# Edge layer: the sum of gathered rows and node rows moves from VectorE into TensorE's turning step

## The chip, the cores and the metric

One core of one Trainium2 chip runs the whole program in one launch. The metric is the device time in microseconds. The kernel before was timed three times: 14959.76, 14921.5 and 14954.75 us, median 14954.75 us.

## What is computed

A graph of 12,500 nodes with 64 features and 400,000 edges sorted by destination passes through four layers, each with a layer norm and a ReLU ahead of it and added onto x. The change touches the first layer alone, the edge layer:

```
edge_features = concatenate([x_i, x_j - x_i])        # x_i = h[dst], x_j = h[src]
h = relu(edge_features @ W1 + b1)
edge_messages = h @ W2 + b2
out = segment_max(edge_messages, dst)
```

The first product splits into a part that depends on the destination alone (table a, with the bias) and a part that depends on the source alone (table b). For an edge it remains to add a row of each, take the ReLU, multiply by W2 and take the running maximum over the edges of one destination.

## The kernel before, in words

Node tables a and b are made first. Then the edge layer walks over 125 blocks of 3,200 edges: each of the 128 partitions (lanes) owns 3,125 edges, and a block is 25 of them in every lane (`K = 25`), so a block's rows are a tile of 128 x 25 x 64 fp32. Five such tiles lie in a ring (`R = 5`). A hardware loop has five blocks in its body and 25 turns.

For block b two tiles are brought in. `ring[:, r]` takes the rows of table b: GpSimd gathers them by 25 indirect transfers (`gather_slot`), several blocks ahead. `fill[:, r]` takes the rows of table a, which stand only at the first edge of each destination; VectorE spreads them with five `copy_predicated` (`fill_steps`). `open_slot` (L1498 on) then does two things on VectorE for the block that comes next: it makes `ckey` (L1507), and it adds `fill` onto `ring` (L1509), after which it posts `summed0`.

TensorE has one queue, written out by hand in `body0`. For each block it multiplies the keys with `ckey` (L2015 to L2017: three fp32 products, two of which accumulate in one place), waits for `summed0`, and turns the first eight columns (`turn`, L2005). Four turns make up the block: 25 columns go in groups of 8, 8, 8 and 1 (`MAXQ`), two columns at a time, so a turn has four pairs, the last one single column: 13 transposes. ScalarE copies each turned group out of PSUM with the ReLU (L1835), and TensorE multiplies it by the block diagonal `w_diag` (L2030, fp32). VectorE takes the maxima from PSUM (`max_steps`, L1476 and L1489).

Between these steps the same queue carries a second job that prepares the sums of later layers: counts of edges per source. VectorE makes one-hot matrices (L712), TensorE multiplies them in bf16 (L1975; into `mixed` for a histogram of 25 products, then into three banks for eight groups of 16 products), ScalarE writes the counts out as bytes (L1819). VectorE makes a group's one-hots as soon as the products that read the buffer before are done, and TensorE writes a bank as soon as ScalarE has emptied it.

TensorE's order within a block is: keys; turn 0; histogram in two parts; then for q = 0 to 3: turn q+1, product q, and one or two groups of counts. VectorE's order is: one-hots of the histogram with the spreading of the next block's `fill` in between; one-hots of the eight count groups with the maxima in between; `open_slot` of the next block. The transfers (SP's loads of `fill`, indices and keys, ScalarE's stores of counts and of the finished rows) wait on VectorE's `filled0` and `scanned` and on arrivals.

Of the kernel before, what the change touches and what calls it, by code (L numbers as in the profile page):

```python
# [15 lines left out]
P = 128  # L16
# [44 lines left out]
def build(nc, x, src, dst, edge_weight, l0_w1, l0_b1, l0_w2, l0_b2, l1_w, l1_b,  # L61
          l2_w1, l2_b1, l2_w2, l2_b2, l3_ws, l3_bs, l3_wn, l3_bn, out):
    f32, bf16, i32, u8 = mybir.dt.float32, mybir.dt.bfloat16, mybir.dt.int32, mybir.dt.uint8
    ALU, ACT, AX = mybir.AluOpType, mybir.ActivationFunctionType, mybir.AxisListType
# [5 lines left out]
    with ctx:  # L70
        def sb(name, shape, dt=f32):
            return ctx.enter_context(nc.sbuf_tensor(name, shape, dt))
# [6 lines left out]
        def sem(name):  # L79

            if name not in sems:
                sems[name] = ctx.enter_context(nc.semaphore(name))
            return sems[name]
# [39 lines left out]
        ring = RF[:, 0:half].rearrange("p (r k f) -> p r k f", r=R, k=K)  # L123
        fill = RF[:, half:2 * half].rearrange("p (r k f) -> p r k f", r=R, k=K)
# [20 lines left out]
        ident = sb("ident", [P, P])  # L145
# [62 lines left out]
        tp = [front[:, k * 512:(k + 1) * 512] for k in range(2)]  # L208
# [14 lines left out]
        flat = lambda a: a.rearrange("p a b -> p (a b)")  # L223
# [94 lines left out]
        def wait(e, name, n):  # L318

            if not (isinstance(n, int) and n <= 0):  # L320
                e.wait_ge(sem(name), n)

        def gate(e):

            e.sem_inc(sem("gate_" + e.engine.name), 1)
# [654 lines left out]
        def pairs(cols):  # L980
            return [cols[a:a + 2] for a in range(0, len(cols), 2)]
# [244 lines left out]
        def _(e):  # L1226
# [41 lines left out]
            loop_chain = Chain(e, "v_loop")  # L1268
# [176 lines left out]
            def settle(chain):  # L1445
                e.wait_ge(sem(chain.name), chain.n)
                chain.clear()
# [52 lines left out]
            def open_slot(b, r, i):  # L1500

                settle(fill_chain)
                e.sem_inc(sem("filled0"), 1)
                wait(e, f"moved{r}", i * (16 * K) + 16 * K)
                wait(e, "keys_turned", b)
                gate(e)
                e.tensor_scalar(ckey[:, :], rel[:, r, :], lane[:, 0:1], None, ALU.is_equal)\  # L1507
                    .then_inc(sem("keyed"), 1)
                loop_chain(e.tensor_tensor(ring[:, r, :, :], ring[:, r, :, :], fill[:, r, :, :], ALU.add))  # L1509
                loop_chain.clear()  # L1510
                e.sem_inc(sem("summed0"), 1)

# [17 lines left out]
            def slot0(b, r, i, nb, nr, ni):  # L1530

                filling = iter(())
                loop_chain(e.tensor_copy(lane_keys[:, :, :, :], qr[:, :, bass.ds(b * K, K)].unsqueeze(3)
                                         .broadcast_to([P, 2, K, 2])))
                if nb is not None:
                    masks_of(nb, nr)
                    filling = fill_steps(nb, nr, ni)
                for h in range(2):
                    for _ in hist_batch(b, h):
                        several(filling, 1)  # L1540
                lane_counts(b, 0)
                for _ in count_batch(b, r, 0):
                    several(filling, 1)
                lane_counts(b, 1)
                taking = max_steps(b, r)
                for v in range(1, VB):
                    for _ in count_batch(b, r, v):
                        several(taking, 1)
                several(taking, K)
                settle(max_chain)  # L1550
                e.sem_inc(sem("scanned"), 1)
                several(filling, K)
                if nb is not None:
                    open_slot(nb, nr, ni)
# [12 lines left out]
            masks_of(0, 0)  # L1567
            several(fill_steps(0, 0, 0), K)
            open_slot(0, 0, 0)
            body0(0)  # L1570
            with e.Fori(1, ITERS - 1) as i:
# [374 lines left out]
        def _(e):  # L1946
            e.wait_ge(sem("const"), 1)
            e.wait_ge(sem("checked"), 1)
            for c in range(2):
                last = e.matmul(pb[0:1, 0:1], bad[:, c:c + 1], ones[:, 0:1], start=c == 0, stop=c == 1)  # L1950
# [9 lines left out]
            for g in range(NGROUPS // 2):  # L1960
                e.wait_ge(sem("rows_vector"), g + 1)
                for k in range(2 * NT):
                    last = e.matmul(pa[:, :], mark_u[:, k // 2, :, k % 2], mark_v[:, k // 2, :, k % 2], start=g + k == 0,
                                    stop=g == NGROUPS // 2 - 1 and k == 2 * NT - 1, skip_group_check=True)
# [34 lines left out]
            def turn(b, r, q):  # L1999

                wait(e, "copied0", b * NQ + q)
                gate(e)
                for k, c in enumerate(pairs(MAXQ[q])):
                    m = len(c) * D
                    last = e.transpose(tp[0][0:m, k * P:(k + 1) * P],  # L2005
                                       ring[:, r, c[0]:c[-1] + 1, :], ident[:, :])
                last.then_inc(sem("turned0"), 1)

            def body0(i):
                for r in range(R):  # L2010
                    b = i * R + r
                    wait(e, "keyed", b + 1)
                    wait(e, "keys_copied", b)
                    gate(e)
                    e.matmul(kp[:, 0:P], crow[:, r, 0:CH], ckey[:, :], start=True, stop=False)  # L2015
                    e.matmul(kp[:, 0:P], ones[0:1, :], less[0:1, r, :], start=False, stop=True)
                    e.matmul(kp[:, P:2 * P], crow[:, r, CH:2 * CH], ckey[:, :], start=True, stop=True)\  # L2017
                        .then_inc(sem("keys_turned"), 1)
                    wait(e, "summed0", b + 1)
                    turn(b, r, 0)  # L2020
                    hist_counts(b, 0)
                    hist_counts(b, 1)
                    for q, cols in enumerate(MAXQ):
                        if q + 1 < NQ:
                            turn(b, r, q + 1)
                        wait(e, "copied0", b * NQ + (q + 1))
                        wait(e, "taken0", b * NQ + (q - 1))
                        for k, c in enumerate(pairs(cols)):
                            m = len(c) * D
                            last = e.matmul(om[q % 2][:, k * P:k * P + m], hT[0:m, q % 2, k * P:(k + 1) * P],  # L2030
                                            w_diag[0:m, 0:m], start=True, stop=True)
                        last.then_inc(sem("products0"), 1)
                        for v in range(max(2 * q - 1, 0), min(2 * q + 1, VB)):
                            block_counts(b, v)
                    for v in range(2 * NQ - 1, VB):
                        block_counts(b, v)
# [9 lines left out]
            for a in range(2):  # L2046
                last = e.transpose(pa[:, a * D:(a + 1) * D], w_lastT[:, a, :], ident[0:D, 0:D])
# [54 lines left out]
```

## Time and profile before

| what | value |
|---|---|
| time, median of three | 14954.75 us |
| the profiled execution | 14950.95 us, of which the span from the first to the last instruction is 14949.1 us |
| TensorE busy (matmul) | 6873.4 us, 46% |
| VectorE busy | 9004.9 us, 60% |
| GpSimd busy | 7922.6 us, 53% |
| ScalarE busy | 5243.9 us, 35% |
| granted TensorE clock, mean | 0.687 |

The edge layer is the stretch from about 0.6 to 5.9 ms. A share of busy time is an average over stages with different limits; what the change does is read from this stretch. In the profile PE is a matmul of TensorE and PEld a load of its stationary operand, DVE is VectorE, ACT is ScalarE, POOL is GpSimd. A tile's rows are `out<-in`. Idle time in brackets is the engine's wait ahead of a row, with what ended it; "issue" is a wait whose end the profile puts down to nothing, "remote" one that ended with a semaphore of unknown origin.

### The profile page before, as it was taken

What the parts mean: (1) busy time and instruction counts of PE and PEld (TensorE: products, weight loads), DVE (VectorE), ACT (ScalarE), POOL (GpSimd) and SP (SyncE); (2) the same over time, 40 slices, a digit from 0 to 9 for tenths busy, and PEclk for the clock granted to TensorE, in tenths of its full rate; (3) what the DMA queues carried; (4) which work ended last, traced back from release to release, by engine and by line L of the source; (5) the groups of instructions that cost most, each with busy time, mean ns of one, the idle gap of its engine ahead of it and who ended that gap; (6) DMA issues with size and microseconds to landing.
All of it is one profiled execution on the core that took longest, in us unless ns stands there. A gap on an engine that the chain in (4) does not pass through costs nothing.

```text
span 14949.1 us, 211103 instructions
## 1 busy us (share of the span) xinstructions
PE 6873.4 (46%) x65666; PEld 4758.9 (32%) x65666; DVE 9004.9 (60%) x11945; ACT 5243.9 (35%) x6955; POOL 7922.6 (53%) x7085
## 2 busy tenths in 40 slices
PE   2155555555555555499799999710000000000055
PEld 1144444444444444255455555400000000000054
DVE  5277777777777777544544344365666666655576
ACT  0133333433443334477677677510000000000000
POOL 4666666666666664311011111367777777777700
PEclk9866666666666666799899899755555555555588
DMA  6444444444444433366466466322222222222197
GB/s 245 180 137 138 130 131 135 126 137 137 133 129 137 138 125 127 111 203 205 137 204 204 148 205 204 121 65 59 58 61 58 61 61 61 61 59 59 47 308 261
DMA packets 1622957, 1983.16 MB, mean 133 GB/s; under 512 B 513957, under 2 KB 1419270, under 8 KB 1617497
## 3 DMA queue, kind: packets, MB, share of 16 engines
q1 hardware_dynamic: 1302057, 1257.39, 28.5%
q10 hardware_dynamic: 94032, 435.46, 7.1%
q0 software_dynamic: 226176, 281.93, 6.9%
q8 instruction: 331, 5.42, 0.1%
q14 instruction: 361, 2.96, 0.1%
HBM read 1171.70 MB, written 816.17 MB: 133 GB/s over the span
## 4 chain that ended last, share of the span: by engine, by line
issue 36%; PE 32%; DVE 22%; another core or an unknown queue 4%; DMA 3%; ACT 2%; ACTq 1%; DVEq 1%; POOL 0%; SPq 0%; POOLq 0%
PE front L796 13%; PE front L802 7%; DVE HM L712 5%; PE bk L1975 4%; DMA sums<-RF 2%; PE front L1975 2%; PE front L2030 2%; DVE stat_tmp L1738 2%; DVE RF L1462 1%; DVE RF L1509 1%; DVE HM L1736 1%; DVE atbase L1737 1%; PE front L404 1%; DVE RF L1717 1%
## 5 line engine op out<-in xcount | busy, mean ns | idle before, releaser
L659 POOL DMA_INDIRECT RF<-tab_edge_b,idx x3125 | 3538.4, 1132 | 1893.5 <-issue 975.3
L1212 POOL DMA_INDIRECT records<-RF,idx x3125 | 3386.8, 1084 | 1085.2 <-issue 1084.9
L712 DVE TENSOR_TENSOR HM<-iota_b,eqw 128x2048 bf16<-128x2048 bf16 x2000 | 2194.3, 1097 | 1182.2 <-PE bk L1975 548.2
L2074 PE MATMUL bk<-RF 128*128 128x64 bf16 x5280 | 188.1, 197 | 4564.2 <-DVE RF L712 4547.9
L896 POOL DMA_INDIRECT agg<-RF,lastT x372 | 528.2, 1420 | 2899.0 <-ACT RF L835 2808.1
L796 PE MATMUL front<-HM,RF 128*64 128x512 bf16 x12276 | 2003.7, 379 | 6.3 <-DVE HM L757 1.1
L1819 ACT ACTIVATE X<-bk 128x392 uint8<-128x392 f32 x2750 | 1310.9, 498 | 1705.0 <-PE bk L1975 674.6
L1975 PE MATMUL bk<-HM 128*128 128x98 bf16 x11000 | 1142.0, 251 | 1546.8 <-issue 954.3
L2074 PEld LDWEIGHTS bk<-RF 128*128 128x128 bf16 x5280 | 176.5, 100 | 4576.4 <-issue 4576.4
L802 PE MATMUL front<-HM,RF 128*64 128x512 bf16 x6138 | 1451.5, 379 | 0.0
L1975 PEld LDWEIGHTS bk<-HM 128*128 128x128 bf16 x11000 | 786.2, 118 | 1862.3 <-issue 1827.5
L796 PE MATMUL front<-RF 128*64 128x512 bf16 x5952 | 1033.6, 381 | 238.6 <-ACT RF L755 238.6
L796 PEld LDWEIGHTS front<-HM,RF 128*64 128x64 bf16 x12276 | 857.5, 110 | 651.5 <-issue 49.2
L1734 DVE TENSOR_TENSOR front<-front,RF 128x1600 f32<-128x1600 f32 x125 | 229.1, 1833 | 1379.8 <-ACT RF L1919 1169.4
L1915 ACT ACTIVATE RF<-qblk 128x50 f32<-128x50 f32 x125 | 31.0, 248 | 2861.5 <-DMA records<-RF,idx 2815.5
L1819 ACT ACTIVATE X<-front 128x392 uint8<-128x392 f32 x1250 | 622.0, 498 | 525.6 <-PE bk L1975 322.6
L755 ACT ACTIVATE RF<-dst_f 128x4096 bf16<-128x4096 uint8 x186 | 672.7, 3617 | 344.7 <-PE front L796 343.6
L1975 PE MATMUL front<-HM 128*128 128x98 bf16 x5000 | 555.9, 252 | 488.5 <-issue 260.2
L757 DVE CAST HM<-dst_f 128x4096 bf16<-128x4096 uint8 x186 | 426.6, 2294 | 561.9 <-PE front L802 328.5
L755 ACT ACTIVATE HM<-dst_f 128x4096 bf16<-128x4096 uint8 (+1 forms) x186 | 702.2, 3822 | 108.5 <-PE front L796 108.5
L802 PE MATMUL front<-RF 128*64 128x512 bf16 x2976 | 725.9, 380 | 0.0
L2030 PE MATMUL front<-w_diag,hT 128*128 128x128 f32 (+1 forms) x3250 | 690.9, 376 | 3.9 <-issue 1.0
(368 smaller groups left out, 14835.2 us busy)
## 6 DMA issues: line engine op xcount, KB each, us to landing
dst_f<-counts SPq DMA_DIRECT2D x465, 512.0 KB
RF<-first_rows SPq DMA_DIRECT2D x250, 800.0 KB
counts<-X ACTq DMA_DIRECT2D x250, 784.0 KB
RF<-records SPq DMA_DIRECT2D x220, 784.0 KB
records<-pivots SPq DMA_DIRECT2D x120, 1400.0 KB
crow<-counts SPq DMA_DIRECT2D x279, 512.0 KB
first_rows<-RF ACTq DMA_DIRECT2D x25, 4000.0 KB
edge_rows<-RF ACTq DMA_DIRECT2D x125, 800.0 KB
```

The costliest lines, as they stand in the source:

```text
L659: e.indirect_dma_start(out=ring[:, r, j, :], out_offset=None, in_=table[:, :], in_offset=bass.IndirectOffsetOnAxis(ap=idx[:, r, own(j):own ...
L712: return e.tensor_tensor(to[:, 0:n, :].rearrange("p k (q h) -> p k q h", h=2), iota_b[:, 0:m].rearrange("p (q h) -> p q h", h=2).unsqueeze ...
L755: e.activation(to, of, ACT.Copy).then_inc(sem("widened_A"), 1)
L757: e.tensor_copy(to, of).then_inc(sem("widened_D"), 1)
L796: last = e.matmul(tp[u][k * D:(k + 1) * D, :], hi_mid[:, t, k * D:(k + 1) * D], part, start=t == 0, stop=t == TILES - 1, skip_group_check= ...
L802: return e.matmul(om[u][k * D:(k + 1) * D, :], low[:, t, :], part, start=t < 2, stop=t >= TILES - 2, skip_group_check=True)
L896: e.indirect_dma_start(out=agg[:, :], out_offset=bass.IndirectOffsetOnAxis(ap=lastT[:, g * GB + k:g * GB + k + 1], axis=0), in_=out_rows[g ...
L1212: e.indirect_dma_start(out=records[:, :], out_offset=bass.IndirectOffsetOnAxis(ap=idx2[:, r, j:j + 1], axis=0), in_=msgs[MSG_OF[r]][:, j, ...
L1819: e.activation(staged[u].rearrange("p (r k) -> p r k", k=P)[:, :, k:k + 4], count_banks[(v * 4 + s) % 3][:, 0:4 * TILES].rearrange("p (k r ...
L1975: return e.matmul(to, by_q, by_r, start=start, stop=stop, skip_group_check=True)
L2030: last = e.matmul(om[q % 2][:, k * P:k * P + m], hT[0:m, q % 2, k * P:(k + 1) * P], w_diag[0:m, 0:m], start=True, stop=True)
L2074: last = e.matmul(unit_banks[k][:, g * D:(g + 1) * D], ohs4[k % 2][:, c, :], planes4[k][a][:, c, :], start=part + a == 0, stop=part == SUB ...
```

## The change

The addition on VectorE goes, and each transpose becomes two products with the identity that accumulate: the first turns the gathered rows, the second turns the nodes' rows onto the same place in PSUM.

```diff
                 e.tensor_scalar(ckey[:, :], rel[:, r, :], lane[:, 0:1], None, ALU.is_equal)\
                     .then_inc(sem("keyed"), 1)
-                loop_chain(e.tensor_tensor(ring[:, r, :, :], ring[:, r, :, :], fill[:, r, :, :], ALU.add))
                 loop_chain.clear()
                 e.sem_inc(sem("summed0"), 1)
...
                 for k, c in enumerate(pairs(MAXQ[q])):
                     m = len(c) * D
-                    last = e.transpose(tp[0][0:m, k * P:(k + 1) * P],
-                                       ring[:, r, c[0]:c[-1] + 1, :], ident[:, :])
+                    e.matmul(tp[0][0:m, k * P:(k + 1) * P], flat(ring[:, r, c[0]:c[-1] + 1, :]), ident[:, :],
+                             start=True, stop=False)
+                    last = e.matmul(tp[0][0:m, k * P:(k + 1) * P], flat(fill[:, r, c[0]:c[-1] + 1, :]), ident[:, :],
+                                    start=False, stop=True)
                 last.then_inc(sem("turned0"), 1)
```

`ring` and `fill` are fp32, and so is the identity. The semaphores, the order of every queue and all transfers stay as they are; `summed0` is posted right after `ckey` is issued.

## Rows read from the trace of the kernel before

**Rows 1.** The page's first part: busy us, share of the span, instructions.

```profile
span 14949.1 us, 211103 instructions
PE 6873.4 (46%) x65666; PEld 4758.9 (32%) x65666; DVE 9004.9 (60%) x11945; ACT 5243.9 (35%) x6955; POOL 7922.6 (53%) x7085
```

**Rows 2.** The page's 40 equal slices: busy share and granted clock in tenths.

```profile
DVE  5277777777777777544544344365666666655576
...
PEclk9866666666666666799899899755555555555588
```

**Rows 3.** Windows, the edge layer: length, each engine's busy us (instructions), clock, DMA share, GB/s.

```profile
core 0: us, PE busy (x) PEld busy (x) DVE busy (x) ACT busy (x) POOL busy (x), PEclk, DMA share, GB/s
625.00:5924.00 5299.00, 2977.37 (x24536) 2402.89 (x24536) 3899.47 (x6325) 2105.96 (x4584) 3461.29 (x3047) 0.63 0.42 133
```

**Rows 4.** One line of the kernel, L1509: min/median/max ns, first and last start.

```profile
L1509 DVE TENSOR_TENSOR RF<-RF x125: 1812/1818/1820, 625.5 to 5924.4; 128x1600 f32<-128x1600 f32 x125
```

**Rows 5.** Groups by line and shape, 1000 to 6000 us: busy us, mean ns, idle.

```profile
L712 DVE TENSOR_TENSOR HM<-iota_b,eqw 128x2048 bf16<-128x2048 bf16 x928 | 1136.6, 1225 | 1067.1 <-PE bk L1975 514.3 <-remote 257.0 <-PE front L1975 152.2
...
L2030 PE MATMUL front<-w_diag,hT 128*128 128x128 f32 x2784 | 578.5, 377 | 0.8 <-issue 0.8
...
L2005 PE MATMUL front<-ident,RF 128*128 128x128 f32 x1392 | 339.7, 393 | 31.6 <-ACT hT L1835 18.3 <-issue 13.2
```

**Rows 6.** Waits, 1000 to 6000 us: who waited for whom, us, times, longest us.

```profile
PE bk L1975 <- issue: 883.3, 687, 5.8
...
DVE HM L712 <- PE bk L1975: 515.4, 257, 5.5
...
PE bk L1975 <- ACT X L1819: 289.5, 381, 4.4
...
PE bk L1975 <- DVE HM L712: 232.3, 199, 5.6
...
PE mixed L1975 <- DVE HM L712: 117.3, 146, 1.5
...
PE kp L2015 <- issue: 115.8, 23, 7.9
```

**Rows 7.** Timeline of one block: start us, us, engine, line, out<-in, count, [idle before].

```profile
3028.12 1.82 DVE L1509 TENSOR_TENSOR RF<-RF 128x1600 f32<-128x1600 f32 x1
...
3029.01 1.13 PE L1975 MATMUL bk<-HM 128*128 128x98 bf16 x8
...
3030.07 0.77 PE L2015 MATMUL kp<-ckey,crow 128*128 128x128 f32 x2
...
3032.08 1.06 PE L2005 MATMUL front<-ident,RF 128*128 128x128 f32 x4
...
3034.17 1.46 PE L1975 MATMUL mixed<-HM 128*128 128x98 bf16 x16 [1.03 <-issue]
...
3036.87 1.08 PE L2005 MATMUL front<-ident,RF 128*128 128x128 f32 x4
...
3037.74 1.91 PE L2030 MATMUL front<-w_diag,hT 128*128 128x128 f32 x8
...
3038.53 1.23 DVE L712 TENSOR_TENSOR HM<-iota_b,eqw 128x2048 bf16<-128x2048 bf16 x1 [1.62 <-PE mixed L1975]
...
3041.48 0.60 ACT L1835 ACTIVATE hT<-front 128x512 f32<-128x512 f32 x1 [6.84 <-remote]
...
3041.52 0.52 PE L1975 MATMUL bk<-HM 128*128 128x98 bf16 x8 [1.86 <-issue]
```

**Rows 8.** Timeline of a later block, the same products of L2030.

```profile
3296.32 1.06 PE L2030 MATMUL front<-w_diag,hT 128*128 128x128 f32 x8
```

**Rows 9.** Windows of two short stretches that hold rows 7 and 8.

```profile
3030.00:3040.00 10.00, 8.08 (x49) 6.74 (x47) 7.67 (x15) 2.36 (x5) 7.87 (x8) 0.50 0.81 262
...
3296.30:3298.00 1.70, 1.08 (x10) 0.89 (x8) 1.70 (x3) 0.00 (x0) 1.20 (x2) 1.00 1.05 410
```

## The prediction

> **What bounds the kernel now.** The busy shares of the page [rows 1] decide nothing by themselves: VectorE is busy 60% over all stages. The slices [rows 2] show where to look: for slices 2 to 16 VectorE stands at seven tenths and TensorE's clock at six. That is the edge layer, 5,299 us long, in which VectorE is busy 3,899 us (74%) and TensorE 2,977 us (56%) at a mean granted clock of 0.63 [rows 3]; 125 blocks make 42.4 us each. Nobody is busy all the time, so the next view is who waits for whom [rows 5, 6]. The largest wait of VectorE is for TensorE: its one-hots stood idle 1,067 us, and the one releaser with a large sum is TensorE's counts. The window of that view holds 116 blocks (1,392 full transposes at 12 a block), so it is 9.2 us a block. In the other direction TensorE waited for VectorE 117 us ahead of the histogram and 232 us ahead of the counts. Last comes one block in order of time [rows 7]: the sum on VectorE ends at 3029.94, TensorE is at that moment still at the counts of the block before, begins the keys at 3030.07 and the first turn at 3032.08. The sum was ready 2.1 us before TensorE could use it. At the keys TensorE waited only 23 times in 116 blocks, 5.0 us each [rows 6], once for each return of the five-block loop. So at the block's boundary TensorE's queue is the later of the two, and the add is not what it waits for.
>
> **What the change removes.** One VectorE instruction a block, 1.82 us [rows 4], 125 times: 227 us of busy time. It would come off the end if VectorE's order set the block's length there. But after the add VectorE makes the histogram's one-hots and then waits for TensorE's histogram (1.62 us in rows 7). Being 1.82 us earlier, it would wait longer at that place. The ends are 0 and -1.82 us a block; I take 0, because of the 2.1 us of slack.
>
> **What it adds.** 13 transposes a block become 26 fp32 products with a 128-column moving operand. The nearest row is L2030, fp32, 128x128 on 128x128. A group of four of its products is eight records, so each product is two, where a transpose is one (four records for four pairs). At the granted clock of 0.50 (1.2 GHz, first row of rows 9) the eight last 1.91 us, and four transposes 1.06 us [rows 7]. Their starts lie 0.214 us apart (transposes from 3032.08 end at 3033.14: 3 x 0.214 and a last one of 0.42). At a clock of 1.00 (2.4 GHz) the eight take 1.06 us [rows 8, 9], with starts 0.11 apart. A full turn becomes 16 records: 1.91 + 8 x 0.214 = 3.62 us at the lower level, 1.06 + 8 x 0.11 = 1.94 us at the upper. A turn of transposes at the upper level I estimate at 1.06 - 4 x 0.11 = 0.62 us. The extra is 2.56 us at the lower level, 1.32 at the upper.
> - Turn 0 comes behind the keys, at the lower level in this block: 2.56 us.
> - Turns 1 and 2 fall where the clock is at times up: the mean of both, 1.94 us each.
> - Turn 3 has one pair, four records for one: 3 x 0.214 = 0.64 us.
>
> Together 7.1 us a block. As a check from the grouped rows [rows 5]: a record of L2030 costs 578.5/2784 = 0.208 us busy, one of L2005 0.244; 52 x 0.208 - 13 x 0.244 = 7.6 us.
>
> **What hides it.** TensorE's waits for VectorE between turn 0 and the first counts: 117.3/116 = 1.0 us ahead of the histogram and 1.86 us ahead of the first counts in the block shown [rows 6, 7]. VectorE gets there earlier after the change, so these waits can be filled entirely: 2.9 us. What is left of turns 0 and 1, 1.6 us, and all of turns 2 and 3 lie in front of products and counts for which ScalarE and then VectorE's next one-hots wait. TensorE's remaining idle time there is mostly the wait for a bank that ScalarE empties only once it was filled (290 us) [rows 6], which moves along with the delay. So 7.1 - 2.9 = 4.2 us a block, 125 x 4.2 = 525 us. Ends: nothing hidden and the clock always low, 3 x 2.56 + 0.64 = 8.3 us, 1,040 us; everything hidden, 0.
>
> **Small terms.** TensorE's code grows by 39 products and 39 loads on 198 each a block (24,536 in 124 blocks, rows 3). If the 5.0 us at the loop's return [rows 6] grew by that fifth, it would be 1 us in five blocks, 25 us in all; it may also not grow. I take 0. Accumulating onto the same place costs nothing in the sum; the upper end is the keys' products, which do so (a rival below). Semaphores: no wait is added. `fill` is now read by TensorE, but its next load waits for VectorE's opening of a later block, behind the maxima that need these turns. The transfers and the gathers keep their releases and move with VectorE.
>
> **The sum.** Profiled execution 14,951 us (span 14,949.1 and 2 us around it), 4 us under the median of the three runs. 14,951 - 0 + 525 = 15,476, so 15,480 us, 3.5% slower.
>
> **Rivals.**
> - *Dear products.* The keys' three products occupy 3030.07 to 3032.08, 0.67 us each [rows 7], where L2030's take 0.43. For it: they too accumulate; and ScalarE's copy of turn 1 began at 3041.48 though that turn's records end at 3037.95, so records can understate TensorE. Against it: their operands change size between products (one has a single row), the turns' don't. Price: 26 x 0.67 - 13 x 0.214 = 14.6 us, less 2.9: 11.7 us a block, about 16,420 us. The Trainium skill (TensorE: Matmul & The Clock Gate, Terms) calls the transpose mode four times faster for fp32; by it a product would be 4 x 0.244 = 0.98 us and the extra 22 us a block; the trace has two records to one, that is, a factor of two.
> - *The clock pays.* TensorE was busy 8.1 of 10 us at 0.50 in the first window of [rows 9], and in the second the clock stood at 1.00. With longer unbroken work turns 0 to 2 could all run at the upper level (3 x 1.32 + 0.35 = 4.3 us), and the three full products, half of them low now, would gain 0.43 us each, 1.3 in all: 3.0, less 2.9 hidden: about 14,960 us. The Trainium skill (the same page, What's actually happening) says that activity releases the throttle. Against it: the keys and turn 0 run at 0.50 though TensorE had hardly a gap from 3028.4 on.
> - *Covered, no change.* TensorE's waits with no named end are 883/116 = 7.6 us a block at the counts alone [rows 6]; if they are free to be filled, all 7.1 us vanish: 14,951 us. Against it: VectorE waits for just these counts.
> - *VectorE's order sets the time.* Its place is the end of the block; VectorE is the busiest engine (74%). If the turns are covered as above and every block also ends 1.82 us earlier, it is 14,951 - 227 = 14,724 us. It decides once TensorE reaches the keys before VectorE has made `ckey`; in rows 7 it comes later.
>
> **How the numbers follow.** Chances: forecast 0.60 (its own range 15,200 to 15,990: clock mostly up, 5.9 - 2.9 with a little more hidden, to nothing hidden); dear products 0.12; the clock 0.09; covered 0.07; VectorE's order 0.12. A measurement tells about 0.3% (45 us) from no change. Faster: 0.12 and 0.02 from the lower side of "covered". Same: half of the clock's case and 0.04 of "covered", 0.09. The rest, 0.77, slower. The range leaves out VectorE's case, the low side of "covered" and the upper half of the dear products, 0.2 in all: 14,940 to 16,400 us.
>
> **What would show it.** After the change L2005's place should have 6,500 records with two different inputs, about 0.21 us busy a record, and TensorE some 800 to 950 us more busy time. The waits of TensorE for VectorE ahead of the histogram should be gone, VectorE's one-hots should wait longer for TensorE than 9.2 us a block, and a block take 46 to 47 us. The forecast is wrong if VectorE's waits for TensorE shrink, if the granted clock of the stretch rises well above 0.63, or if a turn's records lie 0.33 us apart rather than 0.21.

## The result and the profile after

The changed kernel takes 15,152.91 us, median of 7 runs (15,128.19 to 15,165.45), against 14,957.15 us of the kernel before in the same comparison (8 runs): ratio 1.0131, 95% interval [1.0116, 1.0146]. It is slower by 196 us, 1.57 us for each of the 125 blocks. The forecast was 525 us, 4.2 us a block. The direction held, the size did not. The profiled execution has a span of 15,117.2 us.

The page of the changed kernel: its first part, then two rows of the 40 slices; they answer to [rows 1, 2].

```profile
span 15117.2 us, 220728 instructions
PE 7344.4 (49%) x70541; PEld 5272.0 (35%) x70541; DVE 8774.6 (58%) x11820; ACT 5234.6 (35%) x6955; POOL 7827.1 (52%) x7085
...
DVE  5266666666666666644544344366556666665576
...
PEclk9967766666666767699899899855555555555598
```

VectorE lost 230 us of busy time, TensorE gained 471, with 4,875 more records (39 in each of 125 blocks). In the edge layer VectorE's sevens (tenths of a slice) became sixes, and the granted clock, at sixes before, reaches sevens. The window of the edge layer, columns as in [rows 3]:

```profile
625.70:6120.70 5495.00, 3451.13 (x29372) 2919.28 (x29372) 3671.65 (x6201) 2096.25 (x4584) 3372.94 (x3047) 0.70 0.41 128
```

Against the 5,299.00 us of [rows 3] it is 196 us longer, so the whole loss lies here (the two profiled spans differ by 168 us; outside the layer the changed kernel's is 28 us shorter). TensorE is busy 3,451.1 us instead of 2,977.4 (+473.7) and idle 2,043.9 instead of 2,321.6 (-277.7). VectorE's sum is gone (3,899.5 to 3,671.7) and nothing of it shows in the length.

TensorE's groups by line over the edge layer say where these 474 and 278 us come from (busy us, mean ns of one, then idle time ahead of them and its releasers). First the kernel before, the groups that matter:

```profile
L1975 PE MATMUL bk<-HM 128*128 128x98 bf16 x10900 | 1132.0, 251 | 1538.5 <-issue 954.3 <-ACT X L1819 312.2 <-DVE HM L712 244.9
L2030 PE MATMUL front<-w_diag,hT 128*128 128x128 f32 (+1 forms) x3224 | 686.4, 376 | 3.9 <-issue 1.0 <-DVEq L1496 0.2
L1975 PE MATMUL front<-HM 128*128 128x98 bf16 x4956 | 551.2, 252 | 486.0 <-issue 260.2 <-ACT X L1819 115.0 <-DVE HM L712 101.8
...
L1975 PE MATMUL mixed<-HM 128*128 128x98 bf16 x3100 | 288.7, 279 | 143.9 <-DVE HM L712 125.1 <-issue 18.2
```

Then the changed kernel (L1975 is now L1974, L2030 is L2031):

```profile
L1974 PE MATMUL bk<-HM 128*128 128x98 bf16 x10900 | 1074.8, 241 | 1379.9 <-issue 767.6 <-ACT X L1818 333.7 <-DVE HM L712 250.1
...
L2031 PE MATMUL front<-w_diag,hT 128*128 128x128 f32 (+1 forms) x3224 | 546.8, 311 | 38.9 <-issue 35.2 <-DVEq L1496 0.6
L1974 PE MATMUL front<-HM 128*128 128x98 bf16 x4956 | 527.3, 241 | 477.6 <-issue 236.3 <-ACT X L1818 160.0 <-DVE HM L712 70.9
L1974 PE MATMUL mixed<-HM 128*128 128x98 bf16 x3100 | 208.2, 235 | 11.6 <-issue 10.6 <-DVE HM L712 0.7
```

The same instructions, untouched by the change, cost less: the counts and the histogram 1,971.9 us before, 1,810.3 after; the products with `w_diag` 686.4 and 546.8. Together 301 us, 2.4 us a block, because more of them ran at the upper clock. Worked out from the two traces, a product of the counts takes 275 ns on average when it starts at 0.50 and 207 at 1.00, in both kernels; what moved is the share that starts at 1.00: of the counts 35% before and 49% after, of the histogram 3% and 61%, of the products with `w_diag` 32% and 79%. So the new products cost 473.7 + 301 = 775 us net, 6.2 us a block. The idle time ahead of the histogram is gone (143.9 to 11.6). That ahead of the counts fell by 167 us.

The waits of the changed kernel, 1000 to 6000 us (columns as in [rows 6]; the window holds 3% fewer blocks than before):

```profile
DVE HM L712 <- PE bk L1974: 491.4, 198, 6.1
DVE HM L712 <- remote: 479.5, 93, 7.9
ACT hT L1834 <- PE front L2006: 445.4, 223, 5.3
ACT X L1818 <- remote: 401.7, 206, 4.6
ACT hT L1834 <- remote: 309.4, 51, 9.6
...
DVE HM L712 <- PE mixed L1974: 215.0, 53, 8.9
```

VectorE now waits for the histogram (`mixed`), as forecast. Over all its waits for the histogram's semaphore in that window, worked out from the trace, it is about 5.0 us a block instead of 1.4: the 1.82 us of the sum went into waiting. Ahead of its big one-hots (L712, the row below) VectorE waits 1,440 us in the window, against 1,067 in [rows 5]:

```profile
L712 DVE TENSOR_TENSOR HM<-iota_b,eqw 128x2048 bf16<-128x2048 bf16 x899 | 1100.7, 1224 | 1440.4 <-PE bk L1974 475.7 <-remote 452.8 <-PE mixed L1974 215.0
```

One block of the changed kernel in order of time, TensorE, from the keys to the end of the second turn (turn 1), some rows left out (it answers to [rows 7]):

```profile
3027.57 0.48 PE L1974 MATMUL front<-HM 128*128 128x98 bf16 x4 [1.08 <-ACT X L1818]
3027.96 0.88 PE L1974 MATMUL bk<-HM 128*128 128x98 bf16 x8
3028.64 0.76 PE L2016 MATMUL kp<-ckey,crow 128*128 128x128 f32 x2
...
3030.63 0.64 PE L2004 MATMUL front<-ident,RF 128*128 128x128 f32 x2
3031.06 0.63 PE L2006 MATMUL front<-ident,RF 128*128 128x128 f32 x2
...
3034.03 1.29 PE L1974 MATMUL mixed<-HM 128*128 128x98 bf16 x25
3035.16 0.45 PE L2004 MATMUL front<-ident,RF 128*128 128x128 f32 x2
...
3036.78 0.39 PE L2006 MATMUL front<-ident,RF 128*128 128x128 f32 x2
3037.01 0.83 PE L2031 MATMUL front<-w_diag,hT 128*128 128x128 f32 x6
```

Turn 0 has two records for each product, 0.43 us a product (3030.63 to 3031.06); the next line, at 3034.03, is 3.4 us behind its start. Turn 1 has a product each 0.22 us, and from the keys to there TensorE never stopped, where before it stood still 1.03 us ahead of the histogram [rows 7]. Windows of the two stretches, columns as in [rows 3]:

```profile
3028.64:3034.00 5.36, 5.36 (x25) 4.90 (x23) 3.76 (x8) 1.50 (x4) 4.14 (x5) 0.50 0.81 201
3035.60:3037.00 1.40, 1.40 (x15) 1.40 (x14) 0.23 (x1) 0.00 (x0) 1.05 (x2) 1.00 1.02 409
```

The clock is 0.50 (1.2 GHz) in the first and 1.00 (2.4 GHz) in the second, after TensorE had been busy all 5.36 us of the first. The Trainium skill (TensorE: Matmul & The Clock Gate, What's actually happening) says that the throttled state is the default and that activity releases it; the clock of the layer, 0.63 before and 0.70 after, agrees.

### The profile page after: what moved, and what is told of

The parts are those of the page before. It is cut to its first block, busy times and chain, and to the rows that moved or that the text cites. A ratio compares the mean times of both kernels' runs of the same rounds, so it can differ in the third digit from the quotient of the medians.

```text
span 15117.2 us, 220728 instructions
## 1 busy us (share of the span) xinstructions
PE 7344.4 (49%) x70541; PEld 5272.0 (35%) x70541; DVE 8774.6 (58%) x11820; ACT 5234.6 (35%) x6955; POOL 7827.1 (52%) x7085
## 4 chain that ended last, share of the span: by engine, by line
PE 36%; POOL 21%; issue 21%; DVE 11%; another core or an unknown queue 6%; DMA 2%; ACT 2%; ACTq 1%; DVEq 0%; POOLq 0%; SPq 0%
POOL records L1212 20%; PE front L796 13%; PE front L802 6%; PE bk L1974 4%; DVE HM L712 3%; PE front L2004 2%; PE front L1974 2%; DMA sums<-RF 2%; PE front L2006 2%; PE front L2031 2%; ACT X L1818 2%; PE front L404 1%; DVE RF L1765 1%; POOL HM L942 1%
## 5 line engine op out<-in xcount | busy, mean ns | idle before, releaser
L659 POOL DMA_INDIRECT RF<-tab_edge_b,idx x3125 | 3449.9, 1104 | 2177.2 <-DVE HM L712 898.7
L712 DVE TENSOR_TENSOR HM<-iota_b,eqw 128x2048 bf16<-128x2048 bf16 x2000 | 2194.0, 1097 | 1595.9 <-PE bk L1974 518.9
L1974 PE MATMUL bk<-HM 128*128 128x98 bf16 x11000 | 1084.2, 241 | 1385.6 <-issue 767.6
L1974 PEld LDWEIGHTS bk<-HM 128*128 128x128 bf16 x11000 | 741.1, 113 | 1677.1 <-issue 1653.3
L796 PE MATMUL front<-RF 128*64 128x512 bf16 x5952 | 1034.0, 381 | 209.3 <-ACT RF L755 209.3
L2004 PE MATMUL front<-ident,RF 128*128 128x128 f32 (+1 forms) x3250 | 867.8, 360 | 29.5 <-ACT hT L1834 21.3
L2006 PE MATMUL front<-ident,RF 128*128 128x128 f32 (+1 forms) x3250 | 830.2, 348 | 2.6 <-issue 2.4
L1974 PE MATMUL front<-HM 128*128 128x98 bf16 x5000 | 531.8, 241 | 480.3 <-issue 236.3
```

Source lines behind the costliest of these rows:

```text
L659: e.indirect_dma_start(out=ring[:, r, j, :], out_offset=None, in_=table[:, :], in_offset=bass.IndirectOffsetOnAxis(ap=idx[:, r, own(j):own ...
L712: return e.tensor_tensor(to[:, 0:n, :].rearrange("p k (q h) -> p k q h", h=2), iota_b[:, 0:m].rearrange("p (q h) -> p q h", h=2).unsqueeze ...
L796: last = e.matmul(tp[u][k * D:(k + 1) * D, :], hi_mid[:, t, k * D:(k + 1) * D], part, start=t == 0, stop=t == TILES - 1, skip_group_check= ...
L1974: return e.matmul(to, by_q, by_r, start=start, stop=stop, skip_group_check=True)
L2004: e.matmul(tp[0][0:m, k * P:(k + 1) * P], flat(ring[:, r, c[0]:c[-1] + 1, :]), ident[:, :], start=True, stop=False)
L2006: last = e.matmul(tp[0][0:m, k * P:(k + 1) * P], flat(fill[:, r, c[0]:c[-1] + 1, :]), ident[:, :], start=False, stop=True)
```

## The experiments

Runs a to m were timed on chips on which the kernel before takes 14,704 to 14,712 us, runs n to r and v on chips on which it takes 14,946 and 14,971 us, like the comparison above. A ratio is always to the kernel before on the same chip, and ratios of the two levels aren't subtracted from each other. The changed kernel as it is was run at the slower level only.

**One part at a time.** a leaves VectorE's sum out and keeps the transposes; b keeps the sum and has the two products of the change in turn(); c and d have the products in some turns only, transposes in the others.

```diff
 a, against the kernel before
-                loop_chain(e.tensor_tensor(ring[:, r, :, :], ring[:, r, :, :], fill[:, r, :, :], ALU.add))
 c, against the changed kernel, in turn(); d has q > 0
+                    if q == 0:
...
+                    else:
+                        last = e.transpose(tp[0][0:m, k * P:(k + 1) * P], ring[:, r, c[0]:c[-1] + 1, :], ident[:, :])
```

> The kernel before with VectorE's sum taken out and the transposes left as they were (the nodes' rows are left out of the edge layer). Theory, TensorE's queue is the later one at the block's boundary and the sum is covered: about 14,957 us, within 45 us of the kernel before, and VectorE's wait for the histogram grows from 1.2 us a block to about 3. Rival, VectorE's order sets the time and the turns cost what is left: 14,957 - 227 = 14,730 us.

> The turns as two products each, and VectorE's sum kept (the nodes' rows are added twice). Theory, the sum is covered: as the changed kernel, 15,153 us within 45 us. Rival, VectorE's order sets the time: 15,153 + 227 = 15,380 us, and the turns would have cost 423 us, near the 525 forecast.

> No sum on VectorE; two products in turn 0 alone, transposes in turns 1 to 3 (the nodes' rows are left out of 17 of 25 columns). Theory, turn 0 carries most of the loss because the histogram, for which VectorE waits, stands behind it: about 15,100 us. Rival, the loss comes from the later turns, turn 0 is taken up by TensorE's waits ahead of the histogram: within 45 us of the kernel without sum.

> No sum on VectorE; a transpose in turn 0, two products in turns 1 to 3 (the nodes' rows are left out of 8 of 25 columns). Theory, turn 0 carries most of the loss, the later turns are taken up by the waits for banks: about 15,000 us. Rival, the later turns carry it: 15,150 us.

Measured: a 1.0071 [1.0046, 1.0096], b 1.0170 [1.0145, 1.0194], c 1.0130 [1.0105, 1.0154], d 1.0139 [1.0115, 1.0162]. Run a fell out against both theories: without the sum the kernel is slower, not equal and not faster. b lies above the 1.3% that its theory expected, and far below its rival's 2.8%. On top of a, turn 0's products cost 0.6% and those of the other turns 0.7%, so turn 0 doesn't carry most of the loss, as c and d had expected. Whether the parts add can't be told, because the changed kernel was not run at this level.

The traces of a, c and d also show what raised the clock of the other instructions. In c, with turn 0 alone longer, the histogram behind it costs 216 us instead of 280 in a. In d, with the later turns alone longer, it costs 279 as in a, while the products with `w_diag` fell from 666 to 563 us and the counts from 1,702 to 1,585. The histogram's groups over the edge layer in a, c and d:

```profile
L1974 PE MATMUL mixed<-HM 128*128 128x98 bf16 x3100 | 280.0, 280 | 35.4 <-issue 21.6 <-DVE HM L712 13.3
```

```profile
L1974 PE MATMUL mixed<-HM 128*128 128x98 bf16 x3100 | 216.2, 237 | 44.0 <-issue 44.0
```

```profile
L1974 PE MATMUL mixed<-HM 128*128 128x98 bf16 x3100 | 278.7, 280 | 41.4 <-DVE HM L712 32.9 <-issue 8.2
```

**Is it the sum's time or its presence? And the price of a single product.** i keeps the instruction and cuts its length; e keeps the sum and turns each transpose into one fp32 product; h is the kernel before, for its trace (one run, 14,683 us); f puts the histogram of the changed kernel ahead of turn 0.

```diff
 i, against the kernel before
-                loop_chain(e.tensor_tensor(ring[:, r, :, :], ring[:, r, :, :], fill[:, r, :, :], ALU.add))
+                loop_chain(e.tensor_tensor(ring[:, r, :, 0:1], ring[:, r, :, 0:1], fill[:, r, :, 0:1], ALU.add))
 e, against the kernel before, in turn()
-                    last = e.transpose(tp[0][0:m, k * P:(k + 1) * P], ring[:, r, c[0]:c[-1] + 1, :], ident[:, :])
+                    last = e.matmul(tp[0][0:m, k * P:(k + 1) * P], flat(ring[:, r, c[0]:c[-1] + 1, :]), ident[:, :],
+                                    start=True, stop=True)
 f, against the changed kernel
+                    hist_counts(b, 0)
+                    hist_counts(b, 1)
                     wait(e, "summed0", b + 1)
                     turn(b, r, 0)
-                    hist_counts(b, 0)
-                    hist_counts(b, 1)
```

> The kernel before with VectorE's sum cut to one of the 64 features (the nodes' other features are left out of the edge layer): the instruction, its semaphore and its wait stay, its 1.8 us go. The kernel without the sum was 0.7% slower than before. Theory, the time of the sum matters (one-hots that come earlier meet TensorE and the banks badly): as without the sum, 0.7% slower. Rival, the instruction's presence matters (where the loop's code lies): as before, within 0.3%.

> The kernel before, sum kept, each transpose as one product with the identity: half of the added products. Theory, TensorE's added time counts in proportion: with the sum kept the two products cost 1.7%, so one costs 0.5 to 0.9%. Rival, the first of the added products are taken up by waits: within 0.3% of the kernel before.

> The changed kernel with TensorE's two histogram steps put ahead of turn 0. Theory, the wait of VectorE for the histogram (4.8 us a block after the change, 1.2 before), which stands behind the longer turn 0, is what the block gets longer by: that wait falls under 2 us and the time to 0.5% over the kernel before or less. Rival, that wait is slack that is given back later (counts start when ScalarE has emptied the banks): the first counts come later and the time stays at 1.3% over or goes above.

Measured: i 1.0051 [1.0026, 1.0075], e 1.0042 [1.0023, 1.0060], f 1.0218 [1.0175, 1.0261]. The short sum loses nearly as much as no sum, so it is its time that served. e lies a little under the 0.5 to 0.9% expected. In it the edge layer has 26,148 records instead of 24,536, exactly one more for each of 13 products in 124 blocks: an fp32 product is two records where a transpose is one, and TensorE is busy 211 us longer for it, of which 86 us reach the layer's length in the two profiled executions (5,062.1 to 5,147.7; the medians of the runs lie 57 us apart). The theory behind f fell: VectorE's wait for the histogram is about 2.7 us a block over the layer, against 4.9 in the profile of the changed kernel, and the kernel stayed 2.2% over the kernel before. So that wait is not what makes the changed kernel slow.

**What is late when the sum goes?** The waits of h (the kernel before) and of a (on another chip of the same level), 1000 to 5600 us, those ended by no named engine:

```profile
ACT X L1819 <- remote: 333.4, 259, 4.5
...
DVE HM L712 <- remote: 154.7, 63, 6.5
...
ACT hT L1835 <- remote: 45.6, 33, 6.1
```

```profile
ACT X L1818 <- remote: 515.1, 290, 5.4
...
DVE HM L712 <- remote: 399.4, 90, 8.9
...
ACT hT L1834 <- remote: 220.6, 67, 7.1
```

They more than doubled, 534 to 1,135 us. Such waits stand where TensorE's records end long before the engine that waits for them starts. [Rows 7] has one: turn 1's transposes end at 3037.95, ScalarE's copy begins at 3041.48, [6.84 <-remote]. TensorE's records of its next step (L2030, 3037.74 to 3039.65) lie ahead of that copy, so TensorE had gone on in its queue. (The profile models the ends of matmuls, so how late a signal is hangs on that model too.) GpSimd in the same stretch of the kernel before:

```profile
3036.62 1.10 POOL L659 DMA_INDIRECT RF<-tab_edge_b,idx  x1 [0.31 <-issue]
3038.02 0.94 POOL L659 DMA_INDIRECT RF<-tab_edge_b,idx  x1 [0.30 <-issue]
3039.27 1.29 POOL L659 DMA_INDIRECT RF<-tab_edge_b,idx  x1 [0.30 <-issue]
3040.87 0.99 POOL L659 DMA_INDIRECT RF<-tab_edge_b,idx  x1 [0.30 <-issue]
```

It issues gathers with pauses of 0.3 us. Worked out from the trace of the kernel before, over the edge layer, an update of a semaphore of TensorE comes 0.89 us on average after the last recorded end when that end falls inside a gather, and 0.16 us when it falls into a pause of GpSimd of over 1.5 us; in the changed kernel 0.86 and 0.21 us. Sorted by the moment of the update instead, the two are 0.70 and 0.56 us before, and in the changed kernel the order turns round (0.49 and 0.85). That is a correlation, and one that hangs on how it is counted; the next runs take the gathers away.

**Without most of the gathers.** j, k and l issue 5 of the 25 gathers of each block; j has the rest of the kernel before, k of the changed kernel, l of a. m is the changed kernel without the waits that spread its gathers over the block.

```diff
 j, k, l, in gather_slot (the counts in the waits on `moved` follow)
-            for j in range(K):
+            for j in range(K if isinstance(i, int) else 5):
 m, against the changed kernel, in gather_slot
-                if j in (3, 5, 8, 10, 13, 15, 18, 20, 23) and not (isinstance(b, int) and b < 3):
-                    wait(e, "batched", b * (VB + 2) + (j * 2 // 5 - 3 * (VB + 2)))
-                    gate(e)
```

> The kernel before, with 5 of a block's 25 gathers left in the loop (the other columns of the ring keep older rows, which are left out). In the traces TensorE's completion signals come 1.2 to 2 us late on the mean while GpSimd issues gathers and 0.1 to 0.4 us while it rests. Theory, the gathers hold these signals back and the block is made of TensorE, ScalarE and VectorE waiting for late signals: the block falls from 41 to 43 us to 36 or less, over 600 us in all. Rival, the late signals follow TensorE's own dense stretches: within 1.5% of the kernel before.

> The changed kernel with the same 5 of 25 gathers. Theory, without late signals VectorE (31.5 us busy a block) is the next bound and the longer turns have little in front of them to cover: from 100 us faster to 100 us slower than the kernel before with few gathers. Rival, TensorE's queue sets the block whatever the gathers do: 200 us or more slower, as measured with all gathers, up to the 525 of the forecast.

> The kernel without VectorE's sum, transposes kept, with the same 5 of 25 gathers (the nodes' rows are left out too). Theory, with all gathers the loss of 0.5 to 0.7% came from the gathers' late signals moving to other places: without them the sum's 227 us are gained in part, 80 to 230 us faster than the kernel before with few gathers. Rival, VectorE's earlier one-hots themselves disturb TensorE: again 0.5% slower.

> The changed kernel without the nine waits that spread a block's gathers over VectorE's one-hot steps: GpSimd issues the 25 gathers one behind the other and rests at the end. Theory, where the gathers lie decides which steps get late signals: the time moves by more than 0.3% either way, and the late signals move to the stretch in which GpSimd issues. Rival, the place of the gathers does not matter: as the changed kernel, 1.3% over before, within 0.3%.

Measured: j 13,904 us, 0.9453 [0.9432, 0.9474]; k 13,953 us, 0.9496 [0.9473, 0.9519]; l 13,745 us, 0.9344 [0.9325, 0.9363]; m 15,942 us, 1.0850 [1.0821, 1.0879]. The group of VectorE's big one-hots in j (1000 to 4800 us, 110 blocks) and in k (1000 to 4900 us, 112 blocks), columns as in [rows 5]:

```profile
L712 DVE TENSOR_TENSOR HM<-iota_b,eqw 128x2048 bf16<-128x2048 bf16 x884 | 1080.2, 1222 | 140.2 <-DVE RF L1489 66.2 <-DVE stat_incl L1528 25.7 <-PE bk L1975 15.1
```

```profile
L712 DVE TENSOR_TENSOR HM<-iota_b,eqw 128x2048 bf16<-128x2048 bf16 x896 | 1095.2, 1222 | 438.6 <-PE mixed L1974 288.0 <-DVE RF L1489 74.3 <-DVE stat_incl L1527 26.2
```

The waits without a named end are gone, and with them nearly all waiting of VectorE: 140 us in j, against 1,067 over 116 blocks in [rows 5]. Turn 1 of a block in k, TensorE's last record and then ScalarE's copy, 0.15 us behind that record's end (3.5 us in [rows 7]):

```profile
2503.39 0.39 PE L2006 MATMUL front<-ident,RF 128*128 128x128 f32 x2
```

```profile
2503.93 0.60 ACT L1834 ACTIVATE hT<-front 128x512 f32<-128x512 f32 x1 [2.82 <-PE front L2006]
```

With TensorE's signals in time, VectorE is the bound: in j it is busy 3,873 of the layer's 4,274 us. Then the sum's removal is a gain, 160 us of its 227 (l against j), the products cost 209 us (k against l), and the whole change 49 us. VectorE's own busy time is nearly the same with all gathers (3,894 us in h), so the gathers don't cost by slowing its instructions. Runs j to l also move only a fifth of the rows, so they don't part the gathers' transfers from GpSimd's issuing of them. The traces say a little more. In the kernel before, where the DMA engines were over 70% busy for 2.5 us around a recorded end, the update came 0.22 us late on average with GpSimd at rest (0.02 us in j) and 1.52 us inside a gather; inside a gather with the DMA engines under 20% busy it came 0.60 us late. So busy transfers alone don't go with late signals; a gather does, and more so with busy transfers.

**Does the price depend on where the gathers lie?** o is the changed kernel as it is; p and q release its paced gathers 2 and 5 one-hot batches later; r does the latter in the kernel before, v in a; n is the kernel before without pacing.

```diff
 p, q, r, v, in gather_slot (p: 2)
-                    wait(e, "batched", b * (VB + 2) + (j * 2 // 5 - 3 * (VB + 2)))
+                    wait(e, "batched", b * (VB + 2) + (j * 2 // 5 - 3 * (VB + 2) + 5))
 n, against the kernel before: the three lines that m leaves out
```

> The changed kernel unchanged, beside the other three of this call, for its time and its trace on the chip of the experiments. Every theory: 1.1 to 1.5% above the kernel before (measured before: 1.3%).

> The changed kernel with every paced gather released two one-hot batches later, so the pauses of GpSimd (some 8 us a block) fall elsewhere in the block. Theory (the change's cost depends on which of TensorE's signals fall into a gather): its time moves by over 0.3% (45 us) from the unmoved changed kernel, in either direction. Rival (the cost of the change is the products' own time on TensorE, wherever the gathers lie): within 0.3%. Second rival (gathers that come later are late for their block): slower by over 1%, with VectorE's opening waiting for GpSimd's rows.

> As the run before, five batches later (half a block). Theory of the place: it moves by over 0.3% from the unmoved changed kernel, and differs from the shift by two. Rival (products' own time): within 0.3% of both.

> The kernel before with the same shift by five batches. Theory of the place: it moves by over 0.3% from the kernel before and the price of the change at this place (the run before this one minus this) is another than 1.3%, by 0.4 points or more. Rival (the price belongs to the products): the price stays at 1.1 to 1.5%.

> The kernel before with VectorE's sum left out, transposes kept (so the output lacks one of the two terms), and the paced gathers five one-hot batches later. Without the shift the removal cost 0.71%, and the shift alone, with the sum kept, gave 0.2% back. Theory (the removal's loss belongs to where the gathers fell): at most 0.2% above the kernel before. Rival (it belongs to the removal, wherever the gathers lie, as the price of the products does): 0.35 to 0.65% above it.

> The kernel before without the pacing of the gathers. The changed kernel without it was 8.5% above the kernel before, 7% above itself with it. Theory (gathers in one burst hold TensorE's signals back, in either kernel): 6 to 9% above the kernel before, so the price of the change stays between 0.5 and 2% there. Rival (the kernel with transposes and sum has more slack for late signals): 3 to 5% above.

Measured: o 1.0127 [1.0110, 1.0144], p 1.0165 [1.0146, 1.0184], q 1.0112 [1.0093, 1.0132], r 0.9978 [0.9967, 0.9988], v 0.9988 [0.9972, 1.0004], n 1.0691 [1.0653, 1.0730]. The theory of the place fell for the change as a whole: q is within 0.3% of o, only p moved by a little more (58.8 us, 0.39%), and at the place of q and r the change costs 15,124.75/14,907.52 = 1.0146, near its 1.3% before. For the sum's removal alone the loss is gone: v lies 0.1% above r. Whether the place of the gathers or the slower level of those chips did that isn't parted, since a was not run there. The same three waits as above, 1000 to 5600 us, are 696 us in r and 1,106 in v, 59% more, at a price of 0.1%. So that such waits carry the loss of a is argued and not shown. In one burst the gathers cost the kernel before 6.9%, and m, at the other level, stands 8.5% above the kernel before there.

r, the kernel before with gathers five batches later, is the one run with the whole output that is faster than the kernel before, by 0.22%.

## Why the prediction was right in direction and wrong in size

- **VectorE's sum hides nothing at the block's boundary: held.** With all gathers its removal brought no gain, and VectorE's wait for the histogram took it up. Not foreseen is that it can cost: 0.71% in a, though no more than 0.1% in v against r.
- **Two records a product, 0.214 us each at the lower clock and 0.11 at the upper: held.** Turn 0 runs at 0.50 and turn 1 at 1.00 in the block shown. Net the products cost 6.2 us a block, 7.1 in the sum.
- **The clock of everything else: the step that failed.** The sum left the counts and the products with `w_diag` at the price of before. They gave back 301 us, 2.4 us a block. The prediction had this only as the rival "the clock pays", at 0.09, and, of the instructions that the change leaves alone, only for three products; most of it came from the counts and the histogram (162 us), which it left out. Runs c and d show that the longer turns brought it: the work behind a longer turn is what ran at the upper clock. Whether that is because TensorE worked longer without a stop or because products stand where transposes stood isn't parted.
- **What hides it: 2.2 us instead of 2.9, and in part elsewhere.** The wait ahead of the histogram was filled, 132 us, as forecast. The wait ahead of the first counts was not: in the trace it is 1.1 us a block before and 1.4 after. The prediction had taken its 1.86 us from one block, and read as a wait for VectorE a row whose end the profile puts down to nothing ([1.86 <-issue] in [rows 7]). In its place the waits ahead of later counts were filled, of which the prediction had said that they move along with the delay: the idle time ahead of all counts fell by 167 us.

The terms as measured: 6.2 - 2.4 - 2.2 = 1.6 us a block, in place of 7.1 - 0 - 2.9 = 4.2. The failed step is thus the 0 for the clock, 2.4 of the 2.6 us by which the sum missed; the 0.9 us too much for the products and the 0.7 too much for what hides them nearly cancel by chance. This is a balance of TensorE's busy and idle time and no proof that either causes the end. What speaks for it is that the net extra busy time of TensorE went into the layer's length at a similar share in most pairs of profiled executions: 0.41 in e (86 of 211 us), 0.45 from l to k (218 of 486), 0.41 in the change (196 of 474). With products in some turns only it is 0.50 (c against a) and 0.34 (d against a), with the sum kept 0.58 (b against h). It is no rule: with the histogram moved ahead of turn 0 it is 0.83 (f against h), and in a the layer is 159 us longer than in h with TensorE 43 us less busy.
- **The rivals.** Dear products fell: the records lie 0.214 us apart. Covered fell, since 1.57 us a block are left. The clock pays had the mechanism; its time, 14,960 us, was not reached. VectorE's order sets the time only without most gathers (l, -160 us), where TensorE's signals come in time.
- **The signs to look for.** Of those named ahead, the histogram's wait and VectorE's longer waits came; the added busy time did not (474 us against 800 to 950), a block takes 44.0 us and not 46 to 47, and the granted clock rose from 0.63 to 0.70, which was named as a sign that the forecast is wrong.

What stays open: why the sum's removal alone costs time at one level of chips, and why c and d each cost nearly as much there as all products do at the other. In a the waits for late signals grew, but v shows that they can grow without a loss, and which of them the 1.82 us of the sum had kept clear was not found. The levels themselves differ in such waits: over the layer of the kernel before the three are 593 us in h, with a layer of 5,062 us, and 1,071 us in the profile at the slower level, with 5,299 us.

## What to carry to other kernels

Where an engine's clock rises with its work, as TensorE's did here (0.63 to 0.70), price an addition at the engine's net busy time over the stage, with the gain of all its other instructions, and not at the added records alone. Idle time that looks tied to another engine can be filled in part: here 0.34 to 0.58 of the net extra time reached the end in most runs, and 0.83 in one. Before an edit of a wait is called free, look whether the waits have an end that the profile can name; where they don't, see what GpSimd issues at that moment.

## What the runs showed of the hardware

- With gathers in GpSimd's queue, TensorE's semaphore updates come late: 0.89 us on average after an end inside a gather, 0.16 us after one with GpSimd at rest, and busy transfers without a gather don't go with it (0.22 us). With a fifth of the gathers the kernel before is 5.5% faster (803 us), with all of them in one burst 6.9% slower. What part is GpSimd's issuing and what the gathers' own transfers was not told apart.
- Removing an instruction of 1.82 us from VectorE made the kernel 0.71% slower where everything else was the same (a), and not measurably so elsewhere (v against r).
- An fp32 product with the identity is two records where the transpose of the same tile is one (e).
- More work on TensorE made the rest of its work cheaper: a product of the counts costs 241 ns on average instead of 251, one of the histogram 235 instead of 279, one with `w_diag` 311 instead of 376, at 207 and 275 ns a count product at the two clocks before and after alike.
